# A recommender tower on one core: the first chunk's rows, stores, loads, rehearsals and order of pairs

### What is the reference?

```python
e = jnp.stack([tbl_0[ids[:, 0]], ..., tbl_31[ids[:, 31]]], axis=1)      # 1024 x 32 x 16
def _cin_forward(x, Ws, bs):
    x0 = x; h = x; xs = []
    for i in range(3):
        z = (x0[:, :, None, :] * h[:, None, :, :]).reshape(B, F * G, E)
        y = relu(einsum('oc,bce->boe', Ws[i], z) + bs[i][None, :, None])  # 128 maps
        if i != 2: x_keep, h = y[:, :64], y[:, 64:]
        else:      x_keep = y
        xs.append(x_keep)
    return sum(concatenate(xs, axis=1), axis=2)
h = concatenate([z, dense_ctx], axis=1)
h = maximum(h @ W_top1 + b_top1, 0.0)
h = maximum(h @ W_top2 + b_top2, 0.0)
return h @ W_top3
```

### Which lines change?

All of it acts on the start of the kernel and on chunk 0. VectorE writes the rows of the first two chunks straight into the tiles that the gathers read; the subtractions for the low weights of layers 1 and 2 stand behind layer 0 of chunk 0. ScalarE's queue issues two of chunk 0's four stores and its load of `xall`; SyncE's queue issues the other two stores, then block 0 of `xsh` as two loads of one pair, then the blocks in the order 1, 3, 2. TensorE runs four matmuls on the weights of layer 0, whose result is not used, when the stores of chunk 0 are done, and three more behind layer 0. In layer 1 of chunk 0 the pairs are made and used in the order 2, 6, 0, 1, 3, 4, 5, 7 (before: made 0 to 7, used 2, 0, 1, 6, 3, 4, 5, 7).

```diff
+FIRST_MADE = [2, 6, 0, 1, 3, 4, 5, 7]
+FIRST_USE = [2, 6, 0, 1, 3, 4, 5, 7]
+FIRST_LOADS = [1, 3, 2]
+WARM_UP, KEEP_WARM = 4, 3
...
+        def store_group(eng, c, s, j):
+            eng.dma_start(all_copies(j)[c], gathered[s][j * FIELDS:(j + 1) * FIELDS, :]
+                ...).then_inc(scratch_written[s], 16)
...
 # SyncE
+            def feed_first():
+                sp.wait_ge(gather_done[0], 16 * PER_GROUP)
+                for j in range(GROUPS // 2):
+                    store_group(sp, 0, 0, j)
+                sp.wait_ge(scratch_written[0], 16 * GROUPS)
+                load_tiles(0, 0, 0, PAIR, first_pair_loaded)
+                load_tiles(0, 0, PAIR, PAIR, xsh_loaded[0][0])
+                for b in FIRST_LOADS:
+                    load_tiles(0, 0, b * BLOCK, BLOCK, xsh_loaded[0][b])
...
-            for s in range(2):
-                feed(s, s, 0, first=True)
+            feed_first()
+            feed(1, 1, 0, first=True)
 # GpSimd
-            pool.wait_ge(rows_ready, 1)
             for s in range(2):
-                stage_rows(s, s)
-                rows_there()
+                pool.wait_ge(rows_ready, s + 1)
                 for n in range(PER_GROUP):
                     gather(s, n)
             take_square_low(0)
+            pool.wait_ge(rows_ready, 3)
 # ScalarE, behind the high parts of the weights
+            act.wait_ge(gather_done[0], 16 * PER_GROUP)
+            for j in range(GROUPS // 2, GROUPS):
+                store_group(act, 0, 0, j)
+            act.wait_ge(scratch_written[0], 16 * GROUPS)
+            act.dma_start(xall[0][:, :], every_field[0]).then_inc(xall_loaded[0], 16)
 # VectorE
+            for s in range(2):
+                nc.vector.tensor_scalar(rows_now[s][:, :], ids_sb[:, s * PER_GROUP:(s + 1) * PER_GROUP],
+                                        base_sb[:, 0:1], None, ALU.add).then_inc(rows_ready, 1)
             nc.vector.tensor_scalar(rows_sb[:, :], ids_sb[:, :], base_sb[:, 0:1], None,
                                     ALU.add).then_inc(rows_ready, 1)
...
-            for n in (1, 2):
-                dve.wait_ge(high_weights, 1 + n)
-                nc.vector.tensor_tensor(wl[n][:, :, :], wraw[n], wh[n][:, :, :],
-                                        ALU.subtract).then_inc(low_weights, 1)
...
-                layer1(c, s, turn, [0, 1, 2, 3])
+                order = FIRST_MADE if first else MADE[1]
+                layer1(c, s, turn, order[0:4])
                 take_low(1, c, s, 1)
-                layer1(c, s, turn, [4, 5, 6, 7])
+                layer1(c, s, turn, order[4:8])
                 take_low(1, c, s, 5)
...
             dve.wait_ge(xps_ready, 1)
+            dve.wait_ge(first_pair_loaded, 16)
+            layer0(0, 0, 0)
             dve.wait_ge(xsh_loaded[0][0], LOADED)
-            for g in range(L0_PAIRS):
-                layer0(0, 0, g)
+            layer0(0, 0, 1)
+            for n in (1, 2):
+                dve.wait_ge(high_weights, 1 + n)
+                nc.vector.tensor_tensor(wl[n][:, :, :], wraw[n], wh[n][:, :, :],
+                                        ALU.subtract).then_inc(low_weights, 1)
+
+            dve.wait_ge(low_weights, 3)
 # TensorE
-                contract(1, c, s, y1, USE[1])
+                contract(1, c, s, y1, FIRST_USE if first else USE[1])
...
+            def rehearse(times):
+                for _ in range(times):
+                    nc.tensor.matmul(y2, w0[:, 0, :], w0[:, :, :].rearrange("p t m -> p (t m)"),
+                                     start=True, stop=True)
             pe.wait_ge(w0_ready, 1)
+            pe.wait_ge(scratch_written[0], 16 * GROUPS)
+            rehearse(WARM_UP)
             pe.wait_ge(low_weights, 1)
             layer0(0, 0)
+            rehearse(KEEP_WARM)
             pe.wait_ge(w12_loaded, 2 * 16)
             pe.wait_ge(low_weights, 3)
```

More of the change, by code:

```diff
@@ L77 @@
            for n in (1, 2) for k in "WPD")
+assert all([g for g in MADE[1] if KIND[1][g] == k] == [g for g in order if KIND[1][g] == k]
+           for order in (FIRST_MADE, FIRST_USE) for k in "WPD")
+assert FIRST_USE[0] == USE[1][0] and FIRST_USE[-1] == USE[1][-1] and FIRST_MADE[-1] == MADE[1][-1]
 def shift(k, q):
@@ L91, in last_made, with first_of_block @@
     return [g for g in order if block in (None, in_block(g))][-1]
-def first_of_block(layer, g):
-    return [h for h in MADE[layer] if in_block(h) == in_block(g)][0] == g
+def first_of_block(order, g):
+    return [h for h in order if in_block(h) == in_block(g)][0] == g
 def starts_at_zero(c):
@@ L253, in dlrm_tower @@
         xall_loaded = [sem(f"xall_loaded{s}") for s in range(2)]
+        first_pair_loaded = sem("first_pair_loaded")
         xsh_loaded = [[sem(f"xsh_loaded{s}_{b}") for b in range(BLOCKS)] for s in range(2)]
@@ L288, in dlrm_tower, with shifted_rows @@
         y_stored = sem("y_stored")
-        def shifted_rows(b):
-            return bass.AP(tensor=scratch, offset=(FIRST + b * BLOCK) * COLS,
+        def shifted_rows(first, tiles):
+            return bass.AP(tensor=scratch, offset=(FIRST + first) * COLS,
                            ap=[[ROWS * COLS, CHUNKS], [COLS, FIELDS], [GROUPS * COLS, GROUPS],
-                               [1, BLOCK * COLS]])
+                               [1, tiles * COLS]])
         every_field = bass.AP(tensor=scratch, offset=0,
@@ L305, in all_copies @@
                                [1, PER_GROUP * EMBED]])
+        def store_group(eng, c, s, j):
+            eng.dma_start(
+                all_copies(j)[c],
+                gathered[s][j * FIELDS:(j + 1) * FIELDS, :].unsqueeze(1)
+                .to_broadcast([FIELDS, COPIES, PER_GROUP * EMBED]),
+            ).then_inc(scratch_written[s], 16)
         def pools(n, a, b):
@@ L334, in _, with load_tiles @@
             sp.dma_start(ids_sb[:, :], ids).then_inc(ids_loaded, 16)
+            def load_tiles(c, s, first, tiles, loaded):
+                sp.dma_start(xsh[s][:, first:first + tiles, :], shifted_rows(first, tiles)[c]
+                             ).then_inc(loaded, 16)
+            def feed_first():
[7 more added lines that the diff above has]
+                    load_tiles(0, 0, b * BLOCK, BLOCK, xsh_loaded[0][b])
             def feed(c, s, turn, first=False):
@@ L346, in feed @@
                 for j in range(GROUPS):
[L347 to L351, removed]
+                    store_group(sp, c, s, j)
                 sp.wait_ge(scratch_written[s], 16 * GROUPS * (turn + 1))
@@ L357, in feed @@
                         block_free(b)
-                    sp.dma_start(xsh[s][:, b * BLOCK:(b + 1) * BLOCK, :], shifted_rows(b)[c]
-                                 ).then_inc(xsh_loaded[s][b], 16)
-            for s in range(2):
-                feed(s, s, 0, first=True)
+                    load_tiles(c, s, b * BLOCK, BLOCK, xsh_loaded[s][b])
+            feed_first()
+            feed(1, 1, 0, first=True)
             top = [(wt1_sb[:, :, :], wt1[0:2 * 128, :].rearrange("(t p) n -> p t n", p=128)),
@@ L732, in layer1 @@
                 for g in pairs:
-                    if first_of_block(1, g):
+                    if first_of_block(FIRST_MADE if starts_at_zero(c) else MADE[1], g):
                         dve.wait_ge(xsh_loaded[s % 2][in_block(g)], LOADED * (turn + 1))
```

### Where does the old version spend its time?

How to read it: one execution, slowest core, us unless ns; L and a number is a source line. 1 busy time by engine, 2 the same in 40 slices (tenths; PEclk the granted TensorE clock), 3 DMA queues, 4 the chain that set the end, 5 groups by cost and what they waited for, 6 DMA issues and landing times.

```text
span 960.5 us, 11971 instructions
## 1 busy us (share of the span) xinstructions
PE 919.8 (96%) x3152; PEld 593.6 (62%) x3152; DVE 893.7 (93%) x824; ACT 588.0 (61%) x708; POOL 748.8 (78%) x516
## 2 busy tenths in 40 slices
PE   0589999999999999999999999999999999999999
PEld 0256666666666666666666666666666666666665
DVE  1579999999999999999999999999999999999981
ACT  1356666666665666666666666666666666656644
POOL 6588888888888888888898888888888888875510
PEclk9899999999999999999999999999999999999999
DMA  4864345445544553455445435544454355344000
GB/s 144 318 207 175 130 179 189 149 152 194 194 141 153 185 192 138 161 193 177 146 160 188 170 137 186 193 172 131 179 188 159 141 194 194 131 163 182 1 0 1
DMA packets 44702, 153.37 MB, mean 160 GB/s; under 512 B 10023, under 2 KB 23079, under 8 KB 28296
## 3 DMA queue, kind: packets, MB, share of 16 engines
q1 hardware_dynamic: 34760, 148.30, 41.2%
q0 software_dynamic: 8192, 2.11, 2.8%
q10 hardware_dynamic: 1728, 2.69, 0.8%
HBM read 148.87 MB, written 4.20 MB: 159 GB/s over the span
## 4 chain that ended last, share of the span: by engine, by line
PE 94%; POOL 2%; DMA 1%; issue 1%; DVE 1%; ACT 0%; SPq 0%; DVEq 0%; POOLq 0%
PE banks L820 78%; PE banks L830 11%; POOL gathered L393 1%; PE banks L898 1%; PE banks L844 1%; POOL plow L404 1%; DMA xsh<-x_scratch 1%; PE banks L836 1%; PE banks L906 0%; PE banks L846 0%; DMA gathered<-in_tables,rows_now 0%; DVE pfull L684 0%; DMA x_scratch<-gathered 0%; ACT banks L493 0%; DVE whole L700 0%
## 5 line engine op out<-in xcount | busy, mean ns | idle before, releaser
L404 POOL TENSOR_TENSOR plow<-pfull,phigh 128x1024 fp32r<-128x1024 f32 x192 | 456.3, 2393 | 104.5 <-ACT phigh L516 103.6
L820 PE MATMUL banks<-whole,w_whole 128*128 128x512 f32 x640 | 297.2, 595 | 5.0 <-DVE whole L684 5.0
L393 POOL DMA_INDIRECT gathered<-in_tables,rows_now x256 | 246.6, 963 | 65.2 <-issue 56.2
L516 ACT CAST phigh<-pfull 128x1024 fp32r<-128x1024 f32 x192 | 201.2, 1048 | 96.8 <-DVE pfull L684 95.2
L516 ACT CAST dhigh<-banks 128x1024 fp32r<-128x1024 f32 x160 | 162.3, 1015 | 143.0 <-DVE banks L684 142.0
L684 DVE TENSOR_TENSOR pfull<-xsh,banks 128x1024 f32<-128x1024 f32 x192 | 232.3, 1210 | 7.0 <-ACT banks L493 7.0
L684 DVE TENSOR_TENSOR banks<-xsh,banks 128x1024 f32<-128x1024 f32 x160 | 195.8, 1224 | 11.9 <-ACT banks L493 10.7
L693 DVE TENSOR_TENSOR dlow<-banks,dhigh 128x1024 fp32r<-128x1024 f32 x160 | 194.3, 1214 | 0.0
L684 DVE TENSOR_TENSOR whole<-xsh,banks 128x1024 f32<-128x1024 f32 x160 | 193.6, 1210 | 0.0
L820 PE MATMUL banks<-phigh,w_high 128*128 128x512 f32 x384 | 191.1, 498 | 1.3 <-POOL plow L404 1.3
L820 PEld LDWEIGHTS banks<-whole,w_whole 128*128 128x128 f32 x640 | 121.3, 190 | 109.6 <-issue 98.2
(11 more groups left out here) (57 smaller groups left out, 602.5 us busy)
## 6 DMA issues: line engine op xcount, KB each, us to landing
xsh<-x_scratch SPq DMA_DIRECT2D x128, 1024.0 KB, 6.2
xall<-x_scratch SPq DMA_DIRECT2D x32, 256.0 KB, 3.0
gathered<-in_tables,rows_now POOLq DMA_INDIRECT x256, 3.1
x_scratch<-gathered SPq DMA_DIRECT2D x128, 32.0 KB, 1.5
wt_sb<-in_wt SPq DMA_DIRECT2D x2, 512.0 KB
pfull<-in_w_split ACTq DMA_DIRECT2D x1, 768.0 KB, 4.6
pfull<-in_w_split ACTq DMA_DIRECT2D x1, 640.0 KB, 5.7
w_whole<-in_w_whole ACTq DMA_DIRECT2D x1, 384.0 KB, 6.5
```

The source lines that it names most:

```text
L393: pool.indirect_dma_start(out=gathered[s][:, n * EMBED:(n + 1) * EMBED], out_offset=None, in_=tables, in_offset=bass.IndirectOffsetOnAxis( ...
L404: nc.gpsimd.tensor_tensor(plow[k][:, :, :], pfull[:, k, :, :], phigh[k][:, :, :], ALU.subtract).then_inc(low["P"], 1)
L516: nc.scalar.copy((phigh if kind == "P" else dhigh)[k][:, :, :], full).then_inc(high[kind], 1)
L820: last = nc.tensor.matmul(y, w, z, start=start and m == 0, stop=stop and m == len(terms) - 1)
```

### How long did it take before?

| | |
|---|---|
| time, median of 3 (lowest to highest) | 960.99 us (960.16 to 961.61) |
| the profiled execution: its time, its span | 962.32 us, 960.5 us |
| busy over the span: TensorE, VectorE, ScalarE, GpSimd | 919.8, 893.7, 588.0, 748.8 us |
| TensorE busy from 0 to 30 us | 0 us |
| TensorE busy from 56 to 100 us | 41.38 us |
| TensorE, VectorE busy from 100 to 900 us | 800.00, 793.57 us |
| first gather issued, first store issued, first load of `xsh` issued | 4.93, 17.71, 21.36 us |
| `h1` of chunk 0 written by ScalarE | 36.73 to 38.05 us |
| first matmul of layer 1 | 41.71 us |

### Faster or slower?

About level: a run takes 0.4% less time than it did.

| | kernel before | changed kernel |
|---|---|---|
| time, median of 5 (lowest to highest) | 960.99 us (960.16 to 961.61) | 957.24 us (956.37 to 957.55) |
| ratio, 95% interval | | 0.996 [0.9946, 0.9975] |
| the profiled execution: its time, its span | 962.32 us, 960.5 us | 957.55 us, 955.7 us |
| TensorE busy | 919.8 us | 926.0 us |
| `h1` of chunk 0 complete | 38.05 us | 29.69 us |

The kernel became faster by 0.25 to 0.54%. From there to the end both kernels take the same 896.8 us.

What follows compares the result with a forecast made beforehand. TensorE, which never waits again from about 64 us, was taken as the bound, so only an earlier steady state counts: 8.4 us gained up to h1 less 3.5 given back, 4.9 us, predicting 956.0 us, range 953.3 to 958.3.

Steps and rivals of the forecast that it cites:

- 8.4 us gained up to `h1`: Start of the kernel through layer 0 of chunk 0: h1 comes about 8.4 us earlier, near 29.6 us.
- The 3.5 us given back: Layer 1, chunk 0: pair 3's low part ends about 11.7 us after h1 instead of 8.2, costing 3.5 us.
- The gathers: Chunk 0's gathers: first starts about 1.1 us earlier, the 2.31 us one falls to 0.94 us; 2.5 us together.
- Stores and the queue for x: Chunk 0's feeding: two queues store about 0.9 us faster, x leaving SyncE's queue gives 0.7 us.
- The half block: Load of chunk 0's first block: half a block lands some 1.4 us sooner for VectorE's layer 0.
- The warm TensorE in layer 0: Layer 0, chunk 0: rehearsals raise the clock while the load lands, giving 2.9 us more.
- The way by which the prediction allowed for 963 us: Chunk 0: clock falls before layer 0, closing rehearsals run cold 5 us, chunk 1's rows late; slower had 0.02.
- The stretch: From about 64 us TensorE never waits again; this steady state was to begin 4.9 us earlier.

### Why was the prediction right, and where its terms were off?

The prediction gave 956.0 us, with a range of 953.3 to 958.3 us, as 8.4 us gained up to `h1` (the relu output of layer 0 in chunk 0, from which layer 1 is made) less 3.5 us given back in layer 1. The kernel takes 957.24 us, against 960.99 us before.

**Main cause.** The rows of the first chunk are back in SBUF earlier, VectorE starting layer 0 at 22.01 us instead of 28.76, and TensorE, which never waits behind chunk 0, finishes as much earlier as its last wait ends: behind that wait both kernels take 896.8 us. With the feeding alone changed (rows written by VectorE, stores and the load of `xall` on two queues, the first block of the shifted tiles in two loads) the kernel took 957.69 us against 962.27 us of the kernel before, ratio 0.9959 [0.9945, 0.9972]; the full change has 0.996 [0.9946, 0.9975]. The other three parts about cancel. Without the rehearsals the kernel took 958.62 us instead of 957.24, and the same with the subtractions for the low weights early; the times alone hardly set either apart from the changed kernel, but `h1` came 1.63 and 1.45 us later. With the old order of pairs it took 954.69 us, so the new order costs 2.55 us by the medians and 2.8 by the ratios. Of the feeding only the two loads of the first block were tried by themselves (958.30 us as one load).

**The 3.5 us given back: right, and shown from both sides.** The prediction said that the chain of chunk 0 runs through GpSimd's subtractions and not through TensorE, and that with both whole pairs made first pair 3 is made only behind the low part of pair 1, which VectorE subtracts, so that GpSimd is 3.5 us later. The low part of pair 3 ended 11.67 us behind `h1` instead of 8.17. From `h1` to TensorE's last wait the kernel before needs 25.65 us and the changed one 29.18 us. With the new order put alone into the kernel before it was 29.16 us, and the time rose from 961.49 to 963.70 us, ratio 1.0035 [1.0022, 1.0047]. With the old order put back into the changed kernel it was 25.30 us, and the time fell to 954.69 us, ratio to the kernel before 0.9931 [0.9918, 0.9944]. TensorE then started layer 1 at 33.44 us instead of 31.14 us; its early start had only been followed by three waits for GpSimd of 2.01, 1.52 and 1.86 us. The prediction named the subtractions alone: in the trace of the kernel before, the chain from 43.85 to 63.7 us also holds seven gathers of 0.94 to 0.99 us, so it is all of GpSimd's work that sets the pace.

**The gathers: right.** Forecast were 2.5 us from an earlier first gather and an unstretched one; stores began at 15.15 us instead of 17.71, 2.56 us earlier. The cause named was right too: with VectorE's subtraction back at 12.58 us, the gather at 12.75 us took 2.40 us instead of 0.95, and `h1` came 1.45 us later. The Trainium skill, GPSIMD Engine Reference, section Specifications, says that GpSimd shares its SBUF interfaces with VectorE and contends with VectorE instructions that have two SBUF inputs. The traces agree in the main. In each of the eight traces one gather that began beside this subtraction of two SBUF tiles took 1.31 to 2.58 us and ended 0.53 to 0.59 us ahead of the subtraction, whenever it had begun, while of three that began within 0.04 us of the subtraction's start one was held up and two took 0.95 and 0.99 us. And in the changed kernel the gather at 22.76 us, beside VectorE's product of an SBUF tile with a PSUM bank (22.01 to 23.23 us), took 0.94 us.

**Stores and the queue for x: a little too high.** From the first store to the first load of the shifted tiles it was 3.65 us before (17.71 to 21.36) and 2.34 us after, 1.3 us instead of the forecast 1.6 (0.9 for the stores and 0.7 for x). Before, `xall` was issued 0.70 us ahead of that load (20.66 us), so the stores on two queues gave 0.6 us.

**The half block: right for the first pair, nearly nothing for layer 0.** The prediction took 1.4 us for it. In a kernel that loaded block 0 whole, the block was there 5.98 us after its issue, and the first half alone 4.52 us after, so the 1.5 us exist. But the second half then landed 7.35 us after the first issue, TensorE waited 0.79 us for it, and `h1` differed by 0.39 us once the 0.52 us by which that execution was late already ahead of the load are taken off.

**The warm TensorE in layer 0: too high.** The prediction took 2.9 us for layer 0 at full clock; the two rows it gave for that, 6.33 and 3.59 us, differ by 2.74. From VectorE's start of layer 0 to `h1` it was 9.29 us before and 7.68 after, 1.6 us less. Without the rehearsals `h1` came 1.63 us later, 1.29 of it behind VectorE's start of layer 0, and the kernel took 1.4 us more. Two things were left out: a warm TensorE has to wait for the second half, and 6.33 us was one execution's figure; in another execution, unchanged ahead of `h1`, the cold layer 0 took 5.07 us.

These two misses were covered by a third: from the first load's issue to the first pair in place it took 4.52 us where the kernel before needed 7.40, 2.9 us less and not 1.4. A block loaded whole, with `xall` on ScalarE's queue, was there after 5.98 us; with that load ahead of it on SyncE's queue it was there after 7.40 and 7.04 us in two executions. So some 1.1 to 1.4 us came from taking `xall` out of the way. That is argued from few traces, as no two kernels differ in this alone. That the sum up to `h1` came out, 8.36 us measured and 8.4 forecast, was luck: 2.9 us for layer 0 at full clock was 1.3 too high, 1.6 for the queues 0.3 too high, and 1.4 for the load 1.5 too low.

The way by which the prediction allowed for 963 us did not come. The clock did not fall between the rehearsals and layer 0 (its halves took 1.96 and 1.98 us), and the stores of chunk 1 began at 28.42 us instead of 32.08.

**4.8 us in the traces, 3.75 us in the medians.** The stretch begins 4.83 us earlier (4.9 forecast) and the span is 4.8 us shorter. But the profiled execution of the kernel before took 962.32 us, 1.3 us over its median, and the changed one 957.55 us, 0.3 us over its own. That one trace, from which every term was read, began late: its `h1` came at 38.05 us, against 35.38 in another execution with the same instructions up to there. The two distances to the medians make 1.0 of the 1.2 us by which the forecast was too low; the rest is rounding and the spread of the runs. That it was the start, and not a later part, which put that execution above its median fits these figures and was not tried by more traces.

### What carries over to other kernels?

If the engine that bounds the kernel never waits once it runs, a change at the start is worth how much earlier that engine's last wait ends, and no more; follow the chain back from that wait before choosing an order for the engine's own sake. An early start of the bounding engine is worth nothing if the order that allows it delays the slowest helper (here GpSimd, 2.4 us for each low part). Terms of the first microseconds of a trace can vary between executions, here by 2.7 us in `h1` of the kernel before; read them from more than one trace.

### What did the runs show of the hardware that was not expected?

TensorE's granted clock fell to half after short waits, and in some runs only when the engine was busy again without a gap. With the old order put back it waited 1.30 us up to 51.55 us and 1.81 us up to 55.02 us, worked on at full clock for 1.1 us, and then was at a mean of 0.57 from 56 to 60 us. With the low weights early it waited 1.30 and 2.31 us; there the clock fell in the last 0.2 us of the second wait, which ended at 59.78 us:

```profile
59.78 0.80 PE L859 MATMUL banks<-phigh,w_high 128*128 128x512 f32 x1 [2.31 <-POOL plow L432]
60.38 0.63 PE L859 MATMUL banks<-plow,w_high 128*128 128x512 f32 x1
...
63.93 0.40 PE L859 MATMUL banks<-dhigh,w_low 128*128 128x512 f32 x1
```

Matmuls start 0.43 us apart there instead of 0.23. The waits alone do not decide it: without the rehearsals TensorE waited 1.30 us up to 56.00 us and 2.36 us up to 60.02 us, about as long as in the run with the low weights early, and its clock stayed up. The slices of 1 us, first of the kernel with the low weights early, then of the one without rehearsals (granted clock third from the right):

```profile
59.00:60.00 1.00, 0.22 (x1) 0.22 (x2) 1.00 (x2) 0.98 (x2) 0.84 (x2) 0.82 0.00 1
60.00:61.00 1.00, 1.00 (x3) 0.81 (x4) 1.00 (x2) 0.97 (x2) 0.98 (x2) 0.50 0.12 29
...
59.00:60.00 1.00, 0.00 (x0) 0.00 (x0) 1.00 (x2) 0.97 (x2) 0.97 (x1) 1.00 0.00 0
60.00:61.00 1.00, 0.98 (x4) 0.84 (x5) 1.00 (x2) 0.97 (x2) 0.87 (x1) 1.00 0.34 86
```

In the two kernels whose clock fell late the fall lay inside the unbroken stretch, and the span behind its start was 898.3 and 898.1 us; in the changed kernel the fall lay in layer 1 (45 to 49 us), where GpSimd set the pace, and it was 896.8 us. So the same fall cost 1.3 to 1.5 us or much less, depending on where it lay. The Trainium skill, TensorE: Matmul & The Clock Gate, section "Part 1: The HAM clock gate (the 'warmup' mystery)", says that in its measured kernels the gate's ratio took two values only, half and full; the traces agree, as every slice of 1 us wholly inside such a stretch shows 0.50 and the means between come from slices that hold the change. What sets off the fall after waits as short as these was not tried.
